# Eight transposes per PSUM bank and one copy for eight, in the quantizing stage of an attention and int8-FFN layer

### What is the reference?

```python
def attn(x):                                   # 16 heads of 128
    q1, k1, q2, k2, v = (heads(x @ w.T) for w in (q1_w, k1_w, q2_w, k2_w, v_w))
    a1 = softmax(q1 @ k1.T / sqrt(128)); a2 = softmax(q2 @ k2.T / sqrt(128))
    return ((a1 - lam * a2) @ v).merge_heads() @ o_w.T

def ffn(x):
    scale = max(abs(x).max(-1), 1e-7) / 127
    q = clip(round(x / scale), -128, 127)      # int8 per token
    return float16((q @ weight.T) * scale * w_scale + bias)

x = layernorm(x + attn(x))
x = layernorm(x + ffn(x))
```

### What does the change do?

The 16 transposes of a tile are put in two groups of eight. Each group fills the 1024 columns of one PSUM tile, signals once, and is copied to `qT` by one ScalarE instruction with a strided output (8 blocks of 128 columns, 2048 columns apart). A group waits for the copy of the group two before it, which is one of the tile before. The counts that others wait for are changed to match. The order of the tiles on each engine stays.

```diff
                     def transposes(tt):
                         te.wait_ge(sQ, tt + 1)
-                        for j in range(NC_):
-                            gj = tt * NC_ + j
-                            if gj >= 2:
-                                te.wait_ge(sTRE, gj - 1)
-                            te.transpose(
-                                trb[gj % 2][:, 0:128],
-                                qb_sb[:, j * 128:(j + 1) * 128],
-                                id_sb[:],
-                            ).then_inc(sTR, 1)
+                        for grp8 in range(2):
+                            gg = 2 * tt + grp8
+                            if gg >= 2:
+                                te.wait_ge(sTRE, gg - 1)
+                            for j8 in range(8):
+                                j = grp8 * 8 + j8
+                                mm = te.transpose(
+                                    trb[gg % 2][:, j8 * 128:(j8 + 1) * 128],
+                                    qb_sb[:, j * 128:(j + 1) * 128],
+                                    id_sb[:],
+                                )
+                            mm.then_inc(sTR, 1)
...
                     def evacs(tt):
-                        for j in range(NC_):
-                            gj = tt * NC_ + j
-                            sc.wait_ge(sTR, gj + 1)
+                        for grp8 in range(2):
+                            gg = 2 * tt + grp8
+                            sc.wait_ge(sTR, gg + 1)
+                            out_ap = qT_sb[:].rearrange("p (j r) -> p j r", j=NC_)[
+                                :, grp8 * 8:(grp8 + 1) * 8, tt * 128:(tt + 1) * 128]
                             sc.copy(
-                                qT_sb[:, j * S + tt * 128: j * S + tt * 128 + 128],
-                                trb[gj % 2][:, 0:128],
+                                out_ap,
+                                trb[gg % 2][:].rearrange("p (j r) -> p j r", j=8),
                             ).then_inc(sTRE, 1)
...
                         if k >= 1:
-                            ve.wait_ge(sTR, NC_ * k)
+                            ve.wait_ge(sTR, 2 * k)
                         ve.tensor_copy(qb_sb[:], q8_sb[:], inc=(sQ, 1, k + 1))
...
-                    sy.wait_ge(sTRE, NT * NC_)
+                    sy.wait_ge(sTRE, 2 * NT)
...
-                    te.wait_ge(sTRE, NT * NC_)
+                    te.wait_ge(sTRE, 2 * NT)
```

### What does the profiler show before the change?

One profiled execution on the slowest core, in us unless ns is written; L12 is line 12 of the kernel. 1 busy time (PEld: TensorE's weight loads), 2 busy tenths in 40 slices (PEclk: granted clock), 3 DMA queues, 4 the chain that ended last, 5 costly groups with the idle time before them and its releaser, 6 DMA issues. The chain is left out here.

```text
span 3634.8 us, 45807 instructions; the slowest of 8 cores (3618.9 to 3634.8 us)
## 1 busy us (share of the span) xinstructions
PE 3096.3 (85%) x16640; PEld 1400.2 (39%) x16640; DVE 1279.1 (35%) x1521; ACT 1295.8 (36%) x1507; POOL 36.0 (1%) x72
## 2 busy tenths in 40 slices
PE   1974999999999999999999999999999576664797
PEld 1422343535344343435353544434343132231343
DVE  0112323242324333332324232333333254443377
ACT  0250435161615243352517162534435233222132
POOL 0000000000000000000000000000000000000000
PEclk9986999999999999999999999999999687776798
DMA  9653101011010101010101101010000322222333
GB/s 147 145 181 82 33 4 34 3 35 20 17 31 6 31 5 32 4 33 3 34 2 36 26 10 31 5 32 4 4 4 5 129 89 70 75 74 83 116 110 116
DMA packets 98711, 172.83 MB, mean 48 GB/s; under 512 B 73664, under 2 KB 73664, under 8 KB 92096
## 3 DMA queue, kind: packets, MB, share of 16 engines
q0 software_dynamic: 11280, 75.50, 10.8%
q1 hardware_dynamic: 87216, 94.41, 8.0%
HBM read 174.07 MB, written 50.33 MB: 62 GB/s over the span
## 5 line engine op out<-in xcount | busy, mean ns | idle before, releaser
L279 ACT ACTIVATE pb<-psA 128x1024 bf16<-128x1024 f32 x512 | 524.5, 1024 | 1377.9 <-PE psA L243 1377.9
L261 PE MATMUL pS<-pb,ones 128*128 128x512 bf16 x2048 | 610.6, 380 | 0.0
L279 ACT ACTIVATE pb<-psB 128x1024 bf16<-128x1024 f32 x512 | 524.5, 1024 | 132.7 <-PE psB L243 132.7
L257 PE MATMUL pO<-pb,vv 128*128 128x512 bf16 x1024 | 387.0, 378 | 127.7 <-ACT pb L279 116.0
L43 DVE RECIPROCAL r<-sc_ 128x512 f32<-128x512 f32 x128 | 429.2, 3353 | 101.4 <-DMA osc<-oout 87.4
L225 PE MATMUL psA<-xTb,wq 128*128 128x512 bf16 x2048 | 462.9, 379 | 0.0
L225 PE MATMUL psB<-xTb,wq 128*128 128x512 bf16 x2048 | 462.9, 379 | 0.0
L43 DVE COPY sc_<-pS 128x1024 f32<-128x1024 f32 x64 | 78.4, 1224 | 902.3 <-PE pS L261 902.2
L257 PE MATMUL pO<-pb,v 128*128 128x512 bf16 x1024 | 388.1, 379 | 0.0
L243 PE MATMUL psA<-q,k 128*128 128x512 bf16 x1024 | 306.3, 381 | 17.9 <-DVE k L43 17.9
L243 PE MATMUL psB<-q,k 128*128 128x512 bf16 x1024 | 305.0, 379 | 0.0
(11 more groups left out here) (73 smaller groups left out, 1936.1 us busy)
## 6 DMA issues: line engine op xcount, KB each, us to landing
wq<-wqkv POOLq DMA_DIRECT2D x16, 2560.0 KB, 18.0
xin<-x SPq DMA_DIRECT2D x16, 1024.0 KB, 5.3
out<-oo SPq DMA_DIRECT2D x16, 1024.0 KB, 4.7
xTb<-xT POOLq DMA_DIRECT2D x1, 8192.0 KB, 57.2
stg<-wo POOLq DMA_DIRECT2D x16, 512.0 KB, 6.4
wob<-stg SPq DMA_DIRECT2D x16, 512.0 KB, 2.7
stg<-wffn POOLq DMA_DIRECT2D x16, 512.0 KB, 4.6
wfb<-stg SPq DMA_DIRECT2D x16, 512.0 KB, 3.0
```

The source lines that it names most:

```text
L257: te.matmul(pO[:, j * 512:(j + 1) * 512], vv[:, cc * 128:(cc + 1) * 128], pslc, start=(cc == 0), stop=(cc == NC_ - 1))
L261: mm = te.matmul(pS[:, j * 512:(j + 1) * 512], ones_sb[:], pslc, start=(cc == 0), stop=(cc == NC_ - 1))
L279: sc.activation(pb_sb[:, (c % 2) * 1024:(c % 2) * 1024 + 1024], sbank[c % 2][:], AF.Exp, scale=INV_SQRT_HD,).then_inc(sEXP, 1)
```

### How long did it take before?

| what | value |
|---|---|
| median of 3 runs | 3639.08 us (3637.26 to 3641.3) |
| profiled execution: its own time, span of its slowest core | 3636.36 us, 3634.8 us |
| spans of the 8 cores | 3618.9 to 3634.8 us |
| TensorE busy, VectorE busy, ScalarE busy | 3096.3 (85%), 1279.1 (35%), 1295.8 (36%) us |
| second stage, from its first transposes to its last copy | 2934.7 to 3337.2 us |
| L470 copy of one 128x128 bf16 block, PSUM to SBUF | 0.27 us |
| L287 copy of 128x1024 f32, PSUM to SBUF | 1.01 us |
| L213 matmuls of 128 columns, 2048 of them, busy | 137.7 us |

### What happened to the run time?

Change in run time: -3.9%.

With groups of eight the kernel takes 3495.83 us (median; before, beside it, 3640.46 us). The ratio of the times is 0.9611, with a 95% interval of 0.959 to 0.9631: 3.9% faster. The profiled execution took 3492.79 us, its slowest core's span is 3491.2 us; that of before was 3634.8 us, so 143.6 us have to be found.

A forecast was written before the change was run, and what follows sets the result against it. The prediction took the loop of SyncE's store, ocol loads, projection and normalizing as the bound, 17.7 us a tile: 13 x (28.4 - 17.7) = 139 us, plus about 3 at the tail, 3639 - 142 = 3497 us, range 3474 to 3525.

The forecast's parts named there:

- TensorE was held up by the place of ScalarE's copies: In the output projection's tiles, TensorE's transposes waited 135.7 us in all for ScalarE's copies, which stand behind two statistics passes.
- The period: Time per tile of the attention output's projection and normalizing, claimed to fall from 28.4 to 17.7 us over thirteen tiles.
- a third loop: SyncE's store of y, four chained ocol loads, projection, addition and normalizing: 35.4 us for two tiles, 17.7 each, the largest bound.
- The first term: In SyncE's queue, four ocol loads 3.0 us apart, the last landing about 12 us after the store of y.
- loads that hid wholly: If the ocol loads cost TensorE no wait, 15.9 us a tile would give about 3474 us.
- The tail: At the last tile, the ping-pong of TensorE and ScalarE becomes two 1.0 us copies, saving about 3 us.
- The clock: TensorE's granted clock in the projection, lowered only in the slower cases: 19.5 us a tile, or some 30.4 us.
- the two pessimistic cases: Lower TensorE clock in the projection: restarting in each tile, about 3520 us, or for the whole stretch, about 3662 us.
- the lower clock throughout: Projection halves take 14.1 us each, period some 30.4 us, about 3662 us; chance of any slower time 0.02.
- a restart at the lower clock (1.2 GHz) in every tile: TensorE restarts at the lower clock in each projection tile: 19.5 us a tile, about 3520 us; no separate chance given.

### Why was the prediction right?

The prediction was 3497 us; 3495.83 was measured. The main cause of the gain is that TensorE no longer waits for ScalarE's copies: 119.5 us of such waits in thirteen tiles became none. The steps of the prediction, one by one:

**TensorE was held up by the place of ScalarE's copies: right.** A tile's third transpose needed the first copy of the same tile, which stood in ScalarE's order behind a square root that waits for VectorE and two statistics passes of 1.9 us. The prediction named only the passes; they are 4.0 us of a stand of 7.28. In the thirteen tiles between the first transposes and those of the fourteenth tile TensorE waited 119.5 us for these copies before the change and not at all after it, and the stretch went from 368.6 to 228.0 us, 140.6 of the 143.6 us by which the profiled spans differ. Experiments separate what the change does at once. With the same room in PSUM but sixteen small copies the kernel took 3502.99 us, 0.9628 of the time before against 0.9611: the room is the cause, and the larger copies give almost nothing beside it. With copies of four blocks and a quarter of the handshakes but room for only half a tile's transposes it took 0.9837 of the time, 59 us less, with TensorE still waiting 97.2 us for copies in thirteen tiles. And in the kernel before, moving the copies ahead of the statistics and nothing else gave 3547.34 us, 91 us less. So about two thirds of the gain of 142 us is the stand behind the statistics, and one third the turns that the two engines took with two one-block slots (51 us with the stand gone, 59 with it left in).

**The period, which is the time per tile, would not fall to TensorE's 15.3 us, nor to VectorE's 15.9: right.** The prediction took a third loop as the bound, at 17.7 us a tile: SyncE's queue stores y when VectorE has made it, then issues four chained loads of ocol, and half of the projection, an addition and the normalizing stand behind the last. 17.5 us were measured. The loop can be followed in the trace: from a store to the start of the last quarter of the half 11.4 us, that quarter 1.7, the other half 7.1, the addition 1.5, the normalizing 13.3, together 35.0 us for two tiles. The prediction's terms for these were 12, 1.8, 7.1, 1.5 and 13.2, which make 35.6 and not the 35.4 that it wrote; the slip is worth about 1 us in all. The first term was the one too large, as loads are 2.8 us apart where 3.0 was taken from the kernel before. TensorE waited 27.6 us for ocol, which it had not done before the change. With the store moved one tile later in SyncE's order, and the same transfers, these waits vanished, the period was 16.1 us and the kernel took 0.9557 of the time before, about 19 us less than the changed kernel: the loop was the bound, and VectorE's 15.93 us comes next, as computed. The 3474 us that the prediction gave for loads that hid wholly are what this run came to, with 3475.91 and 3478.94 us. The Trainium skill's "DMA: Bandwidth & Descriptors", section "Anatomy of one DMA — SWDGE (gpsimd) path", gives a transfer that GpSimd issues a fixed part of about 2.0 us that does not depend on its size. The trace agrees in kind for SyncE's transfers: a load of ocol of 128 KB lands after 2.3 us and the store of y, of 512 KB, after 3.0 us, so most of a load's time does not come from its size, and a chain of four loads pays that part four times.

**The tail: right, with 3.6 us (33.7 to 30.1) for the 3 us of the sum.** In the last tile the turns of TensorE and ScalarE are replaced by two copies of 1.0 us.

**The clock: a cost that the sum held without naming it.** The prediction worked with whole periods, so the lower clock of the kernel before was inside its 28.4 us. The 416 matmuls of the first half of each tile took 114.6 us, with a granted clock of 0.79 over the stretch; with the store moved later, where the clock was 1.00 and no load interrupted them, they took 91.9 us. So the lower clock cost about 22.7 us in these matmuls. The changed kernel took 99.5 us for them and so got 15.1 back. Of the other 7.6 us, 1.9 are one half at the lower clock; the rest goes with halves that are broken up by waits for loads, as four quarters of 1.89 us make 7.56 and not 7.07. Of the two pessimistic cases, the lower clock throughout (3662 us) did not come, and a restart at the lower clock (1.2 GHz) in every tile (3520 us) came in one tile alone: after its wait of 3.7 us for ocol the half took 8.98 us instead of 7.07, with a granted clock of 0.54 at its start. The later waits, of at most 2.1 us, left the clock at 1.00.

The gain of the stretch adds up so: 119.5 us of waits for copies gone, 27.6 us of waits for loads come in, 15.1 us less for the first halves, and the remaining 140.6 - 119.5 + 27.6 - 15.1 = 33.6 us mostly from transposes that follow one another (sixteen in about 1.1 us) instead of one pair for each pair of copies.

### What carries over to other kernels?

A ring of buffers between two engines has to hold what the producer makes before the consumer's program order lets it begin; if it is shorter, the producer stands behind the consumer's earlier, unrelated work, and larger batches in a ring that is still too short leave the stand where it is (59 us of the 142 came from them here, and the room brought the whole). When such a stand is removed, work out every loop that closes over the tile, the queues' included: here the gain ended at a chain of small loads behind a store in one in-order queue, not at the busiest engine, and one tile of distance between store and loads gave a further 0.6%. A group's time at a lower granted clock is part of the price of the wait before it.

### What did the runs show of the hardware?

The clock was lost without any long wait. With one-block transposes and the copies ahead of the statistics, TensorE never waited longer than 0.4 us for a copy in the thirteen tiles. Yet in the tile read, sixteen transposes drawn out over 5.5 us ended slower than they began (0.26 us instead of 0.22). The granted clock fell from 1.00 to 0.83 and 0.60 in the 3 us stretches from 3068 and 3071 us, the half after them took 8 us, and over the thirteen tiles the clock was 0.90. In the changed kernel sixteen transposes back to back, and waits for loads of up to 2.1 us between quarters of a half, left the clock at 1.00, while one wait of 3.7 us was followed by 0.54:

```profile
2941.35 8.98 PE L453 MATMUL pattnL<-woS,ocol 128*128 128x512 bf16 x32 [3.72 <-DMA ocol<-osc]
```

Whether it is the gaps or the transposes themselves that let the clock fall, no run here separates.

ScalarE's copy from PSUM took 0.27 us for 128 columns, 0.58 for 512 and 1.0 for 1024, but eight of 128 columns in a row took only 1.45 to 1.55 us, as they overlap: the saving of a batch was a third, not the half that the single durations suggest.
